# Adjacency and expert weights laid out anew in DRAM: pieces at multiples of 4096 bytes in longer rows, weights by contiguous quarters

**Trace summary.** The page is one execution under the profiler, slowest core; times in us unless marked ns, Lnnn a source line. Parts: engine busy times, 40 slices in busy tenths (PEclk is TensorE's granted clock), DMA queues, the critical chain, the costliest instruction groups (busy, mean ns, idle before and its releaser), DMA issues.

```text
span 263.3 us, 3798 instructions; the slowest of 8 cores (249.4 to 263.3 us)
## 1 busy us (share of the span) xinstructions
PE 232.5 (88%) x1226; PEld 198.5 (75%) x1226; DVE 213.4 (81%) x387; ACT 170.4 (65%) x245; POOL 65.6 (25%) x50
## 2 busy tenths in 40 slices
PE   2775995999609993999999999999999999999995
PEld 2674995999508872888888887888878788887783
DVE  0578995898566997699799969999986995798994
ACT  1346753676366737396959768897757866947661
POOL 0100021010041300345080004522002327835641
PEclk9979799899957998699999999999999999999999
DMA  6999999977998999979997999999999800001001
GB/s 137 290 313 303 317 255 293 277 247 187 264 263 308 282 256 305 320 240 258 292 316 225 283 300 345 307 316 333 310 284 314 348 5 0 1 0 41 0 0 39
DMA packets 20304, 60.37 MB, mean 229 GB/s; under 512 B 2311, under 2 KB 4036, under 8 KB 20286
## 3 DMA queue, kind: packets, MB, share of 16 engines
q1 hardware_dynamic: 20286, 60.14, 73.8%
HBM read 59.49 MB, written 0.64 MB: 228 GB/s over the span
## 4 chain that ended last, share of the span: by engine, by line
PE 56%; DMA 25%; DVE 10%; issue 4%; ACT 3%; DVEq 0%; SPq 0%; ACTq 0%
PE acc L439 12%; DMA hid_sb<-itemT_dram 12%; PE acc L440 12%; PE acc L441 12%; DMA raw<-adjT_dram 10%; DVE adj_lo L756 6%; DMA xT_sb<-w_dram 4%; PE hid L452 3%; PE hid L439 3%; PE hid L441 3%; PE hid L440 3%; PE y L439 2%; PE y L441 2%; PE y L440 2%; ACT adj_hi L588 1%
## 5 line engine op out<-in xcount | busy, mean ns | idle before, releaser
L588 ACT ACTIVATE adj_hi<-raw 128x1000 fp32r<-128x1000 f32 (+1 forms) x109 | 107.3, 992 | 42.2 <-DMA raw<-adjT_dram 37.4
L756 DVE TENSOR_TENSOR adj_lo<-raw,adj_hi 128x1000 fp32r<-128x1000 f32 x97 | 118.5, 1241 | 14.6 <-ACT adj_hi L588 13.7
L439 PE MATMUL acc<-adj_hi,h_hi 128*128 128x500 f32 (+1 forms) x234 | 88.1, 376 | 0.9 <-DVE adj_lo L756 0.7
L440 PE MATMUL acc<-adj_lo,h_hi 128*128 128x500 f32 (+1 forms) x234 | 84.8, 362 | 0.0
L441 PE MATMUL acc<-adj_hi,h_lo 128*128 128x500 f32 (+1 forms) x234 | 84.6, 362 | 0.0
L439 PEld LDWEIGHTS acc<-adj_hi,h_hi 128*128 128x128 f32 x234 | 46.4, 198 | 7.3 <-issue 2.5
L441 PEld LDWEIGHTS acc<-adj_hi,h_lo 128*128 128x128 f32 x234 | 46.1, 197 | 6.2
L702 POOL TENSOR_TENSOR hid_lo<-hid_sb,hid_hi 128x500 fp32r<-128x500 f32 (+1 forms) x22 | 32.8, 1499 | 71.9 <-ACT hid_hi L588 64.3
L440 PEld LDWEIGHTS acc<-adj_lo,h_hi 128*128 128x128 f32 x234 | 46.5, 199 | 4.6
L622 ACT ACTIVATE pre<-hid,cst 128x250 f32<-128x250 f32 (+1 forms) x32 | 18.1, 567 | 9.8 <-PE hid L441 8.5
L452 PE MATMUL hid<-x1T,hid_sb 128*128 128x128 f32 x80 | 14.6, 342 | 10.9 <-DMA hid_sb<-itemT_dram 10.8
(11 more groups left out here) (122 smaller groups left out, 303.4 us busy)
## 6 DMA issues: line engine op xcount, KB each, us to landing
raw<-adjT_dram SPq DMA_DIRECT2D x97, 500.0 KB, 7.2
hid_sb<-itemT_dram SPq DMA_DIRECT2D x19, 256.0 KB, 8.1
x1T<-w_dram SPq DMA_DIRECT2D x4, 256.0 KB, 8.3
xT_sb<-w_dram SPq DMA_DIRECT2D x4, 256.0 KB, 10.3
raw<-adjT_dram SPq DMA_DIRECT2D x2, 250.0 KB, 4.5
xT_sb<-xT_dram SPq DMA_DIRECT2D x2, 250.0 KB, 6.7
x_rows<-x_dram SPq DMA_DIRECT2D x2, 224.0 KB
raw<-adjT_dram SPq DMA_DIRECT2D x1, 375.0 KB, 5.9
```

What stands on the lines that cost most here:

```text
L439: pe.matmul(out, hi, m_hi, start=start, stop=False)
L440: pe.matmul(out, hi, m_lo, start=False, stop=False)
L588: return act.activation(out, in_, ACT.Copy)
L756: last = dve.tensor_tensor(adj_lo[:, c % LO_RING, 0:n], raw[:, c % RING, 0:n], adj_hi[:, c % HI_RING, 0:n], ALU.subtract)
```

**Starting point.**

| what | value |
| --- | --- |
| measured time, median of 3 runs | 266.38 us (265.73 to 266.69) |
| span of the profiled execution, slowest core | 263.3 us |
| spans of the eight cores | 249.4 to 263.3 us |
| PE (TensorE) busy | 232.5 us, 88% |
| DVE (VectorE) busy | 213.4 us, 81% |
| ACT (ScalarE) busy | 170.4 us, 65% |
| read from HBM | 59.49 MB, 228 GB/s over the span |
| packets of the data queue | 20,286 with 60.14 MB, 73.8% of 16 engines' span |
| chain that ended last | PE 56%, DMA 25%, DVE 10% |

**Computes.**

```python
def _L0_gnn_ref(user_feat, item_feat, adj, W_item, b_item, W_user, b_user):
    h = item_feat @ W_item.T + b_item
    b = user_feat @ W_user.T + b_user
    return jax.nn.relu(adj @ h + b)

def _L0_ffn_ref(x, Wg, bg, bias, W1, b1, W2, b2):       # TOP_K = 2, 8 experts
    x_flat = x.reshape(-1, 128)
    gate_logits = x_flat @ Wg + bg + bias
    topk_vals, topk_idx = jax.lax.top_k(gate_logits, TOP_K)
    topk_w = jax.nn.softmax(topk_vals, axis=-1)
    combine = (jax.nn.one_hot(topk_idx, NUM_EXPERTS, dtype=x.dtype) * topk_w[..., None]).sum(axis=1)
    h = jax.nn.relu(jnp.einsum('td,edh->teh', x_flat, W1) + b1)
    y = jnp.einsum('teh,ehd->ted', h, W2) + b2
    return jnp.einsum('ted,te->td', y, combine).reshape(x.shape)

x = x + _L0_gnn_ref(_layernorm(x), L0_gnn_item_feat, adj, ...)
x = x + _L0_ffn_ref(_layernorm(x)[None], L0_ffn_Wg, ...)[0]
# x 10000x128, adj 10000x10000, item_feat 10000x128, W1 8x128x256, W2 8x256x128; all float32
```

**Modification.** In DRAM, the block's adjacency is a matrix of 128 rows, one for each SBUF partition. Before, a row holds its pieces end to end, a piece being what one load takes for one partition: 4,000 bytes. A row is 79 x 250 x 4 = 79,000 bytes in block 0 and 158,000 bytes in the others. After, piece i begins at byte i x 4096 of its row, and a row is longer: 82,432 bytes in block 0, 164,352 in the others. Each load still takes the same bytes of data. Each quarter of the expert weights was 2,048 bytes out of every row of 8,192; now it is one stretch of 262,144 bytes. The arrays are made before the launch. The order of the loads, their waits and all work on the engines are unchanged.

```diff
+ROW = SLOT_COLS
 CHUNKS = [(b, t, min(SLOT_COLS // w, TILES - t))
           for b, w in enumerate(WIDTHS) for t in range(0, TILES, SLOT_COLS // w)]
...
-                sp.dma_start(raw[:, c % RING, 0:n * w], adjT[b][:, t * w:(t + n) * w])\
+                at = t // (SLOT_COLS // w) * ROW
+                sp.dma_start(raw[:, c % RING, 0:n * w], adjT[b][:, at:at + n * w])\
                   .then_inc(raw_loaded[c % RING], 16)
...
-                    sp.dma_start(w_raw[i], (w1, w2)[i % 2][:, quarter(i // 2)]).then_inc(w_loaded[i], 16)
+                    sp.dma_start(w_raw[i], (w1, w2)[i % 2][i // 2]).then_inc(w_loaded[i], 16)
...
     def adj_layout(v):
 
-        t = items_padded(v.T)
-        return t.reshape(TILES, P, len(v)).transpose(1, 0, 2).reshape(P, TILES * len(v))
+        n = SLOT_COLS // len(v)
+        loads = (TILES + n - 1) // n
+        t = items_padded(v.T).reshape(TILES, P, len(v)).transpose(1, 0, 2)
+        rows = np.zeros((P, (loads + loads % 2) * ROW + 128), f32)
+        for i in range(loads):
+            part = t[:, i * n:(i + 1) * n].reshape(P, -1)
+            rows[:, i * ROW:i * ROW + part.shape[1]] = part
+        return rows
+
+    def quarters(v):
+
+        return v.reshape(P, 4, QUARTER).transpose(1, 0, 2)
...
-        "w1": a["L0_ffn_W1"].reshape(E, D, HC, PER).transpose(1, 2, 0, 3).reshape(D, HC * P),
-        "w2": a["L0_ffn_W2"].reshape(E, HC, PER, D).transpose(0, 2, 1, 3).reshape(P, HC * D),
+        "w1": quarters(a["L0_ffn_W1"].reshape(E, D, HC, PER).transpose(1, 2, 0, 3).reshape(D, HC * P)),
+        "w2": quarters(a["L0_ffn_W2"].reshape(E, HC, PER, D).transpose(0, 2, 1, 3).reshape(P, HC * D)),
```

**Predicted.** Memory feeds the kernel to about 145 us, then TensorE bounds it. Adjacency's 3.8 us and at most 1 us for weights, partly lost in VectorE waits, leave 3.4 us: 266.4 - 3.4 = 263.0 us, range 258.5 to 267.3 (8 in 10).

**Effect.** Change in run time: -1.5%.

The changed kernel takes 261.92 us (median of 4 runs, 261.48 to 262.44), the kernel before 266.06 us in the same series (265.00 to 266.69): a ratio of 0.9853, 95% interval 0.9824 to 0.9881. The forecast was 263.0 us.

A forecast was written before the change was run, and what follows sets the result against it.

The forecast's parts named there:

- Up to 145 us the core is fed by memory, after that by TensorE: Slowest core: DMA 0.87 to 0.97 busy, TensorE idle 22.4 us until 145 us; then TensorE 65.56 of 66 us busy.
- 3% off the adjacency's cost, 3.8 us: Adjacency loads in the memory-fed part: pieces beginning at multiples of 512 bytes read cheaper, 127 x 0.03 = 3.8 us.
- For the weight loads at most 1 us together: Five or so weight loads in the memory-fed part: contiguous quarters save at most 1 us together.
- The strongest way to the other side: a regular pitch lets rows fall upon the same parts of memory, 269.5 us: Adjacency loads: regular pitch makes packets and eight cores' loads collide, 2 to 3% dearer; slower by over 0.5% had 0.16.

**Why the prediction was right on the time and wrong on the reason.**

The forecast was 263.0 us, faster by 1.3%; the kernel measured 261.92 us, faster by 1.5% (0.9853, interval 0.9824 to 0.9881). The number was right; the term that carried it was not. A gain of 3.8 us was put on the adjacency, which gave none, and at most 1 us on the weights, which gave 4 to 5 us; that the two errors cancel is luck.

The main cause is the layout of the expert weights. With each weight quarter contiguous in DRAM and the adjacency untouched, the kernel took 257.68 us (257.09 to 258.35), where the kernel before took 262.73 us on the same chip, a ratio of 0.980 (0.973 to 0.987); with 261.62 us, the median of 6 of its 13 executions, it is 0.985. Either is the whole gain. With the new adjacency layout alone the ratio was 1.011 (1.004 to 1.018).

**"Up to 145 us the core is fed by memory, after that by TensorE" was right.** TensorE's idle time before 145 us fell from 22.4 to 18.6 us on the slowest cores of the two traces, and from 145 to 211 us it was 65.56 us busy before and 65.45 after. Two readings inside this step were off: VectorE was not some 85% but 81% busy in that part (30.48 + 29.48 + 51.93 of 138.4 us), and not five or so but all eight weight loads are issued in it, from 27.9 to 121.7 us on core 5.

**"3% off the adjacency's cost, 3.8 us" was wrong.** This was the step that failed. The estimate took it that a piece which begins at a multiple of 512 bytes is read more cheaply than one that begins anywhere. Adjacency packets of 4,000 bytes took 194 ns on average before and 205 after; in the other kernels with the old adjacency layout they took 195 to 201 ns, in those with the new one 200 (weights as before) and 199 (shifted, or without its pad). Moving every piece of the changed kernel 128 bytes on left it at a ratio of 0.985 (0.978 to 0.992), and leaving the 512-byte pad off the rows left it at 0.986 (0.975 to 0.997); both kernels have the contiguous weights. The Trainium skill, page "DMA: Bandwidth & Descriptors", section "How a descriptor splits into AXI transactions", says that reads begin at multiples of 256 bytes, so that a late start costs extra transfers. No run here shows such a cost: packets of 199 ns with the shift, 205 without it, are the wrong way round.

**"For the weight loads at most 1 us together" was wrong; they brought all of it.** The clue had been read and then priced too low. Of two loads of 256 KB, the items landed after 8.1 us and the weights after 8.3 and 10.3; it is a load of the latter kind, 10.64 us long, that stood in the chain that ended last (4%). Before the change a weight packet took 156 ns on average (the last six weight loads, 768 packets a core), and 15.8% took over 250 ns; with contiguous quarters it is 96 ns and 2.7%. If the first two loads gained as much, this is an estimated 1,024 x 60 ns / 16 engines = 3.8 us of engine time a core. The measured saving was 262.73 - 257.68 = 5.1 us, or 261.62 - 257.68 = 3.9 us.

Where it reaches the engines can be read from ScalarE, which makes the high part of every tile that is loaded. Before 145 us it stood idle, on the mean of the eight cores, 2.5 us for weight loads and 19.2 us for adjacency loads before, and 1.2 and 16.0 us with contiguous weights alone: 4.5 us less, over two thirds of it in waits for the adjacency. All loads go through one queue, and an adjacency load that was issued while a weight load was under way (between 45 and 145 us) landed after 8.4 us on average before and 7.4 us with contiguous weights; the others after 6.2 and 6.4. This is why a median of 7.2 us over all adjacency loads hides it. The pages of the slowest cores agree, before and with contiguous weights alone (idle time of ScalarE over the whole span, then the part put down to adjacency loads):

```profile
L588 ACT ACTIVATE adj_hi<-raw 128x1000 fp32r<-128x1000 f32 (+1 forms) x109 | 107.3, 992 | 42.2 <-DMA raw<-adjT_dram 37.4
L588 ACT ACTIVATE adj_hi<-raw 128x1000 fp32r<-128x1000 f32 (+1 forms) x109 | 107.3, 992 | 31.9 <-DMA raw<-adjT_dram 25.3
```

The timelines of ScalarE in the slowest core show a weight load from near, before and with contiguous weights alone (start, length, line, tiles, idle time ahead):

```profile
77.13 1.04 ACT L588 ACTIVATE adj_hi<-raw 128x1000 fp32r<-128x1000 f32 x1 [0.66 <-DMA raw<-adjT_dram]
78.08 0.79 ACT L613 ACTIVATE rows<-turn_a,shift,rstd 125x128 f32<-125x128 f32 x2
80.08 0.63 ACT L588 ACTIVATE w_hi<-xT_sb 128x512 fp32r<-128x512 f32 x1 [1.22 <-DMA xT_sb<-w_dram]
80.62 0.36 ACT L588 ACTIVATE cols<-turn_b 128x250 f32<-128x250 f32 x1
81.01 0.41 ACT L588 ACTIVATE ln_hi<-cols 128x250 fp32r<-128x250 f32 x1
```

```profile
71.61 1.04 ACT L588 ACTIVATE adj_hi<-raw 128x1000 fp32r<-128x1000 f32 x1 [1.34 <-DMA raw<-adjT_dram]
72.55 0.79 ACT L613 ACTIVATE rows<-turn_a,shift,rstd 125x128 f32<-125x128 f32 x2
74.55 0.63 ACT L588 ACTIVATE w_hi<-xT_sb 128x512 fp32r<-128x512 f32 x1 [1.21 <-DMA xT_sb<-w_dram]
75.08 0.36 ACT L588 ACTIVATE cols<-turn_b 128x250 f32<-128x250 f32 x1
75.48 0.41 ACT L588 ACTIVATE ln_hi<-cols 128x250 fp32r<-128x250 f32 x1
```

The weight load for `xT_sb` was issued at 69.4 us in the first and at 67.25 in the second (views of the issuing line), and its split `w_hi` began at 80.08 and 74.55: 10.7 us and 7.3 us from issue to use. But ScalarE waited for it for only 1.2 us in both: where the two kernels differ are the waits for the adjacency loads around it. The two profiles come from different series, so these differences carry the spread between executions as well.

**"The strongest way to the other side: a regular pitch lets rows fall upon the same parts of memory, 269.5 us" named the right property, the row pitch, for the wrong matrix.** The dear pitch was the old one of the weights. Put back in a stronger form, each quarter alone in rows of 8,192 bytes, it cost 269.14 us where rows of 4,096 bytes took 260.66 on the same chip, and 203 ns a packet against 107. For the adjacency the rival is not refuted: with its new layout alone the kernel was 1.1% slower, and its packets took 200 ns against 197 with the old layout on the same chip. The pad has no part in that: without it, in rows of 81,920 and 163,840 bytes, the packets took 199 ns.

The saving is not the removal of a power of two as such. Weight rows of 4,096, 16,384 and 32,768 bytes took 107, 128 and 115 ns a packet, and rows of 8,704 bytes 119, all between the contiguous 96 and the 156 of 8,192. Two things add up: any gap costs a little, and 8,192 much more. Why this pitch, whether it is banks or channels of one memory, the eight cores meeting each other there, or both, stays open; no run looked at it. The spread between cores hints at a meeting: before, the mean weight packet was between 130 and 200 ns on different cores, with contiguous quarters between 92 and 102.

Whether the adjacency layout costs something, or only brings nothing, is also not settled. Laid anew alone it says 1.011, but the whole change (0.9853) and the weights alone (0.980, or 0.985) were timed in different series, and their intervals overlap. In the series of the weights alone (257.68 us), the whole change took 259.09 us with its pieces shifted and 257.81 us without its pad: 1.4 and 0.1 us more.

**What to carry to other kernels.**

When a small load lands later than a larger or an equal one beside it, look at how its rows lie in DRAM before touching the big streams: here 8 loads with 2 of 60 MB carried the whole gain, most of it through loads that stood in order behind them. Lay a tile that is loaded on its own without gaps in DRAM; padding the rows by 512 bytes took a weight packet from 156 to 119 ns, and no gaps to 96. Compare kinds of packet by their mean and their slow tail, as the median of 84 ns was the same in every layout; and tell the packets of one load from others of the same size by the order of the queue.

**What the runs showed of the hardware that had not been expected.**

Packets of 2,048 bytes from 128 rows took 96, 107, 156, 128 and 115 ns on average at pitches of 2,048, 4,096, 8,192, 16,384 and 32,768 bytes, with eight cores loading, one profiled execution each: a peak at 8,192, not a rise. The Trainium skill, page "DMA: Bandwidth & Descriptors", section "Latency and other measured facts", tells of copies slowed at row pitches of 2 MiB and more against 512 KiB, and advises a pad of a few KiB or contiguous tiles. Here a pitch of 8,192 bytes was already dear, and contiguous tiles did help most.

A packet of 4,000 bytes took the same time within some 6% wherever it began: 194 to 201 ns with pieces end to end, 199, 200 and 205 ns at multiples of 512 bytes, 199 ns at 128 bytes behind them.
